# Feed-forward prologue: k weight split first, r weight in two pairs around the first half of the k product, v weight behind it, first chunk's mix by blocks

### What does this kernel compute?

```python
def ffn(x, W_r, W_k, W_v, mu_r, mu_k):          # on _layernorm(x)
    x_prev = jnp.concatenate([jnp.zeros((B, 1, C), x.dtype), x[:, :-1, :]], axis=1)
    xr = mu_r * x + (1.0 - mu_r) * x_prev
    xk = mu_k * x + (1.0 - mu_k) * x_prev
    r = jax.nn.sigmoid(jnp.einsum('btc,dc->btd', xr, W_r))
    k = jnp.einsum('btc,dc->btd', xk, W_k)
    k_act = jnp.square(jax.nn.relu(k))
    return r * jnp.einsum('btc,dc->btd', k_act, W_v)

x = x + 0.5 * ffn(_layernorm(x), ...)
x = x + attn(_layernorm(x), ...)                # selective scan, untouched here
x = x + 0.5 * ffn(_layernorm(x), ...)
```

### What was edited?

The loads are issued in the order x, k weight, mu, r weight, v weight, each weight with its own semaphore. The groups of k weight are turned ahead of chunk 0's tokens; two groups of r weight follow these, two more stand in the middle of the first k product, and v weight follows that product. VectorE splits v weight behind the second chunk's norm. The first chunk's shift, mix and high copy are done in four blocks with a semaphore each, and its low part in four subtractions.

```diff
--- before.py
+++ after.py
@@ -104,7 +104,8 @@
         ps_t = [ctx.enter_context(nc.psum_tensor(f"{name}_ps_t{n}", [P, 512], F32)) for n in range(2)]
 
         s_id = sem("ident_made")
-        s_w = sem("weights_loaded")
+        s_w = [sem(f"weight_loaded{n}") for n in range(3)]
+        s_mu = sem("mu_loaded")
         s_x = [sem(f"x_loaded{n}") for n in range(NX)]
         s_wt = sem("weight_transposed")
         s_wh = sem("weight_high_ready")
@@ -117,6 +118,8 @@
         s_tc = sem("xhT_ready")
         s_prev = sem("prev_column_ready")
         s_dsh = sem("dsh_ready")
+        s_dsh0 = sem("first_dsh_ready")
+        s_hi0 = sem("first_mix_high_ready")
         s_mk = sem("xk_mixed")
         s_mr = sem("xr_mixed")
         s_hi = sem("mix_high_ready")
@@ -143,6 +146,12 @@
         s_cen = sem("w_in_centred")
         block = ctx.enter_context(nc.Block())
 
+        W_ORDER = (1, 0, 2)
+
+        def groups(nth, of=range(NB)):
+
+            return [(NB * nth + o, W_ORDER[nth], o) for o in of]
+
         def over_chunks(eng, prologue, body):
 
             if prologue:
@@ -162,11 +171,12 @@
         @block.sync
         def _(sp):
             sp.dma_start(x[0][:, :, :], x_v[0]).then_inc(s_x[0], 16)
-            for n, w in enumerate((w_r, w_k, w_v)):
-                sp.dma_start(w_nat[n], w.rearrange("(o p) c -> p o c", p=P)).then_inc(s_w, 16)
+            sp.dma_start(w_nat[1], w_k.rearrange("(o p) c -> p o c", p=P)).then_inc(s_w[1], 16)
             for n, m in enumerate((mu_r, mu_k)):
                 sp.dma_start(mu[:, n, :], m.rearrange("(o p) -> p o", p=P),
-                             allow_slow_non_contiguous=True).then_inc(s_w, 16)
+                             allow_slow_non_contiguous=True).then_inc(s_mu, 16)
+            sp.dma_start(w_nat[0], w_r.rearrange("(o p) c -> p o c", p=P)).then_inc(s_w[0], 16)
+            sp.dma_start(w_nat[2], w_v.rearrange("(o p) c -> p o c", p=P)).then_inc(s_w[2], 16)
             for c in range(1, NX):
                 if c == NX - 1:
                     sp.wait_ge(s_wt, 3 * NB)
@@ -225,15 +235,20 @@
             def shift(i, slot):
                 pool.wait_ge(s_tc, NB * (i + 1))
                 pool.wait_ge(s_prev, i + 1)
-
-                if not (isinstance(i, int) and i == 0):
-                    pool.wait_ge(s_xr, i)
+                pool.wait_ge(s_xr, i)
                 nc.gpsimd.tensor_tensor(dsh[:, :, :], xhT[:, slot, :, 1:FT + 1], xhT[:, slot, :, 0:FT],
                                         ALU.subtract).then_inc(s_dsh, 1)
 
+            def first_shift():
+                pool.wait_ge(s_prev, 1)
+                for f in range(NB):
+                    pool.wait_ge(s_tc, f + 1)
+                    nc.gpsimd.tensor_tensor(dsh[:, f, :], xhT[:, 0, f, 1:FT + 1], xhT[:, 0, f, 0:FT],
+                                            ALU.subtract).then_inc(s_dsh0, 1)
+
             def prologue():
                 power(0, 0)
-                shift(0, 0)
+                first_shift()
                 power(0, 1)
                 shift(1, 1)
                 power(0, 2)
@@ -252,10 +267,15 @@
 
         @block.scalar
         def _(act):
-            def copy_weights():
-                for g in range(3 * NB):
+            def copy_weights(nth, of=range(NB)):
+                for g, n, o in groups(nth, of):
                     act.wait_ge(s_wt, g + 1)
-                    nc.scalar.activation(w_hi[:, g // NB, g % NB, :], ps_t[g % 2][:, :], ACT.Copy).then_inc(s_wh, 1)
+                    nc.scalar.activation(w_hi[:, n, o, :], ps_t[o % 2][:, :], ACT.Copy).then_inc(s_wh, 1)
+
+            def first_high_xk():
+                for f in range(NB):
+                    act.wait_ge(s_mk, f + 1)
+                    nc.scalar.activation(xk_hi[:, f, :], mix[:, f, :], ACT.Copy).then_inc(s_hi0, 1)
 
             def copy_xhT(i, slot, seq_start):
 
@@ -284,9 +304,9 @@
                 act.wait_ge(s_mr, NB * (i + 1))
                 nc.scalar.activation(xr_hi[:, :, :], mix[:, :, :], ACT.Copy).then_inc(s_hi, 1)
 
-            def copy_k(i):
-
-                for d in range(NB):
+            def copy_k(i, tiles=range(NB)):
+
+                for d in tiles:
                     act.wait_ge(s_kr, 2 * NB * i + d + 1)
                     nc.scalar.activation(ka[:, d, :], ps_kr[d % 2][:, :], ACT.Relu).then_inc(s_kre, 1)
                     act.wait_ge(s_kre, 2 * NB * i + d + 1)
@@ -304,11 +324,15 @@
 
             def prologue():
                 act.wait_ge(s_id, 3)
+                copy_weights(0)
                 copy_xhT(0, 0, True)
-                copy_weights()
-                high_xk(0)
+                first_high_xk()
+                copy_weights(1, range(2))
                 high_xr(0)
-                copy_k(0)
+                copy_k(0, range(2))
+                copy_weights(1, range(2, NB))
+                copy_k(0, range(2, NB))
+                copy_weights(2)
                 copy_xhT(1, 1, False)
                 high_xk(1)
                 copy_r(0, range(FJ))
@@ -366,7 +390,10 @@
 
             def mixed(i, slot, n, lo, hi, done, low):
 
-                dve.wait_ge(s_dsh, i + 1)
+                if isinstance(i, int) and i == 0:
+                    dve.wait_ge(s_dsh0, NB)
+                else:
+                    dve.wait_ge(s_dsh, i)
                 if n == 0:
                     dve.wait_ge(s_xk, i + 1)
                 elif not (isinstance(i, int) and i == 0):
@@ -374,7 +401,7 @@
                 for f in range(NB):
                     V.scalar_tensor_tensor(out=mix[:, f, :], in0=dsh[:, f, :], scalar=mu[:, n, f:f + 1],
                                            in1=xhT[:, slot, f, 0:FT], op0=ALU.mult, op1=ALU.add).then_inc(done, 1)
-                dve.wait_ge(s_hi, 2 * i + 2 - n)
+                dve.wait_ge(s_hi, 2 * i + 1 - n)
                 V.tensor_tensor(lo[:, :, :], mix[:, :, :], hi[:, :, :].bitcast(F32), ALU.subtract).then_inc(low, 1)
 
             def mixed_k(i, slot):
@@ -399,15 +426,31 @@
                         ins = V.tensor_tensor(w, w, ps_kr[c % 2][:, :], ALU.subtract)
                     ins.then_inc(s_cen, 1)
 
+            def split_weights(nth, of=range(NB)):
+                for g, n, o in groups(nth, of):
+                    dve.wait_ge(s_wh, g + 1)
+                    V.tensor_tensor(w_lo[:, n, o, :], ps_t[o % 2][:, :], w_hi[:, n, o, :].bitcast(F32),
+                                    ALU.subtract).then_inc(s_wc, 1)
+
+            def first_mixed_k():
+                dve.wait_ge(s_mu, 2 * 16)
+                for f in range(NB):
+                    dve.wait_ge(s_dsh0, f + 1)
+                    V.scalar_tensor_tensor(out=mix[:, f, :], in0=dsh[:, f, :], scalar=mu[:, 1, f:f + 1],
+                                           in1=xhT[:, 0, f, 0:FT], op0=ALU.mult, op1=ALU.add).then_inc(s_mk, 1)
+                for f in range(NB):
+                    dve.wait_ge(s_hi0, f + 1)
+                    ins = V.tensor_tensor(xk_lo[:, f, :], mix[:, f, :], xk_hi[:, f, :].bitcast(F32), ALU.subtract)
+                ins.then_inc(s_xk, 1)
+
             norm1(0, 0, 0, 1)
-            dve.wait_ge(s_w, 5 * 16)
-            for g in range(3 * NB):
-                dve.wait_ge(s_wh, g + 1)
-                V.tensor_tensor(w_lo[:, g // NB, g % NB, :], ps_t[g % 2][:, :],
-                                w_hi[:, g // NB, g % NB, :].bitcast(F32), ALU.subtract).then_inc(s_wc, 1)
-            mixed_k(0, 0)
+            split_weights(0)
+            first_mixed_k()
+            split_weights(1, range(2))
             mixed_r(0, 0)
+            split_weights(1, range(2, NB))
             norm1(1, 1, 1, 1)
+            split_weights(2)
             split_k(0)
             mixed_k(1, 1)
             norm1(2, 2, 2, 1)
@@ -455,16 +498,18 @@
         def _(pe):
             M = nc.tensor
 
-            def turn_weights():
-                for g in range(3 * NB):
-
-                    if g >= 2:
+            def turn_weights(nth, of=range(NB)):
+                for g, n, c in groups(nth, of):
+
+                    if c == 0:
+                        pe.wait_ge(s_w[n], 16)
+                    if c >= 2 or nth == 2:
                         pe.wait_ge(s_wc, g - 1)
-                    else:
-                        pe.wait_ge(s_tc, NB)
+                    elif nth == 1:
+                        pe.wait_ge(s_tc, NB - 1 + c)
                     for o in range(NB):
-                        ins = M.transpose(ps_t[g % 2][:, o * P:(o + 1) * P],
-                                          w_nat[g // NB][:, o, (g % NB) * P:(g % NB + 1) * P], ident[:, :])
+                        ins = M.transpose(ps_t[c % 2][:, o * P:(o + 1) * P],
+                                          w_nat[n][:, o, c * P:(c + 1) * P], ident[:, :])
                     ins.then_inc(s_wt, 1)
 
             def turn(i, src, ready, done, copied_before):
@@ -480,9 +525,11 @@
                 def bank(f):
                     if f >= 2:
```

(17 more changed lines are left out.)

### What does the profiler show before the change?

The page is one execution under the profiler, slowest core; times in us unless marked ns, Lnnn a source line. Parts: engine busy times, 40 slices in busy tenths (PEclk is TensorE's granted clock), DMA queues, the critical chain, the costliest instruction groups (busy, mean ns, idle before and its releaser), DMA issues. The chain is left out here.

```text
span 5605.3 us, 85023 instructions
## 1 busy us (share of the span) xinstructions
PE 5416.8 (97%) x23584; PEld 4379.3 (78%) x23584; DVE 4952.6 (88%) x8180; ACT 3483.7 (62%) x8814; POOL 4270.3 (76%) x2671
## 2 busy tenths in 40 slices
PE   7999989999999999999999999999999999979999
PEld 6777778887777778787878787777878878857777
DVE  6888789999999999999999999999999999966775
ACT  4444356676667666766666676666766676644443
POOL 2233279999999999999999999999999999931110
PEclk9999999999999999999999999999999999989999
DMA  3212221111111111111111111111111111121111
GB/s 85 90 67 90 79 102 35 47 56 55 51 42 42 42 43 42 43 42 43 46 43 43 45 52 50 58 46 43 42 43 42 43 42 43 46 94 57 56 52 45
DMA packets 140164, 298.66 MB, mean 53 GB/s; under 512 B 23424, under 2 KB 41888, under 8 KB 139680
## 3 DMA queue, kind: packets, MB, share of 16 engines
q1 hardware_dynamic: 139680, 293.09, 15.6%
HBM read 223.79 MB, written 69.27 MB: 52 GB/s over the span
## 5 line engine op out<-in xcount | busy, mean ns | idle before, releaser
L849 POOL TENSOR_TENSOR mx_dbu<-mx_bs,mx_du 128x1024 f32<-128x1024 f32 x1024 | 2415.6, 2359 | 41.4 <-POOL mx_du L842 31.1
L977 ACT ACTIVATE mx_ps_da<-mx_dl,mx_a 128x256 f32<-128x256 f32 x4096 | 1774.6, 464 | 72.3 <-DVE mx_hp L1056 37.8
L1056 DVE TENSOR_TENSOR_SCAN mx_hp<-mx_ps_da,mx_hst,mx_dbu 128x256 f32<-128x256 f32 x2048 | 1498.8, 732 | 0.3 <-ACT mx_ps_da L977 0.3
L1056 DVE TENSOR_TENSOR_SCAN mx_ps_da<-mx_ps_da,mx_hst,mx_dbu 128x256 f32<-128x256 f32 x2048 | 1416.7, 737 | 31.2 <-ACT mx_ps_da L977 24.5
L830 POOL TENSOR_TENSOR mx_hp<-mx_hp,mx_cs 128x512 f32<-128x512 f32 x1024 | 1304.3, 1274 | 4.1 <-ACT mx_hst L911 4.1
L1211 PE MATMUL mx_ps_y<-mx_hp,mx_ident 128*128 128x256 f32 x4096 | 1054.8, 380 | 0.0
L1202 PE MATMUL mx_ps_y<-mx_hc,mx_ident 128*128 128x256 f32 x4096 | 1051.2, 379 | 0.0
L1178 PE MATMUL mx_ps_m<-mx_u,mx_w_dt 128*128 128x256 f32 x4128 | 957.2, 386 | 35.1 <-issue 35.1
L1178 PEld LDWEIGHTS mx_ps_m<-mx_u,mx_w_dt 128*128 128x128 f32 x4128 | 799.2, 194 | 153.1 <-issue 40.4
L1211 PEld LDWEIGHTS mx_ps_y<-mx_hp,mx_ident 128*128 128x128 f32 x4096 | 774.1, 190 | 174.6 <-issue 60.4
L929 ACT ACTIVATE mx_hst<-mx_ps_da 128x2 f32<-128x2 f32 x1022 | 173.9, 170 | 1140.1 <-DVE mx_hc L1068 1114.2
(11 more groups left out here) (107 smaller groups left out, 6748.8 us busy)
## 6 DMA issues: line engine op xcount, KB each, us to landing
mx_bs<-bc_scratch SPq DMA_DIRECT2D x132, 512.0 KB, 3.7
mx_cs<-bc_scratch SPq DMA_DIRECT2D x132, 512.0 KB, 4.2
mx_hT<-hT_scratch SPq DMA_DIRECT2D x34, 518.0 KB, 4.0
hT_scratch<-f_h2T SPq DMA_DIRECT2D x16, 1024.0 KB, 5.6
mx_xo<-xs_scratch SPq DMA_DIRECT2D x32, 512.0 KB, 5.8
x_scratch<-mx_xo SPq DMA_DIRECT2D x32, 512.0 KB, 5.2
f_x<-x_scratch SPq DMA_DIRECT2D x16, 1024.0 KB, 5.6
out_dram<-f_x SPq DMA_DIRECT2D x16, 1024.0 KB, 4.3
```

The source lines that it names most:

```text
L849: G.tensor_tensor(dbu[:, n % NM], bs[:, g], bcast(du[:, b % 2, :], SG), ALU.mult).then_inc(s_m1, 1)
L977: ins = A.activation(ps_da[DA_BANK[p]][:, k, :], dl[:, b % NL, :], ACT.Exp, scale=a_sb[:, b, s:s + 1])
L1056: ins = V.tensor_tensor_scan(da if half == 0 else hp[:, n % NH, k, :], da, dbu[:, n % NM, s, :], hst[:, b, SG * g + s:SG * g + s + 1], ALU ...
```

### What were the times without the change?

| | |
|---|---|
| time, median of 3 | 5610.91 us (5607.39 to 5615.93) |
| profiled execution, its own time | 5607.14 us |
| its span | 5605.3 us |
| TensorE busy | 5416.8 us (97%) |
| VectorE busy | 4952.6 us (88%) |
| GpSimd busy | 4270.3 us (76%) |
| ScalarE busy | 3483.7 us (62%) |

### What did the forecast say?

TensorE, busy 97% of the span, was taken to bound the kernel, waiting in each feed-forward phase's prologue. Two prologue gains of 6 to 10 us each, likeliest 16 us together, gave 5595 us, range 5586 to 5606.

### Did it help?

The kernel needs nearly the same time, 0.21% less.

The changed kernel took 5596.06 us (median of 10, 5591.10 to 5600.51), the kernel before 5606.55 us beside it (median of 10). The medians lie 10.5 us apart. The ratio over all executions is 0.9979 with a 95% interval of 0.9971 to 0.9987: faster by 0.21%, 11.8 us of 5606.55. The forecast time was 5595 us.

A forecast was written before the change was run, and what follows sets the result against it.

The forecast's parts named there:

- The time and its sign: Whole kernel: 5595 us, likeliest gain 16 us or 0.3%; chance 0.78 of faster by over 0.2%, 0.18 within 0.2%.
- Main cause: Prologue of each feed-forward phase: TensorE waits for a chain through all other engines; reordering it gains 6 to 10 us each.
- the early start of the first k product is not the gain: First phase: k product starts 14 us earlier, but the second chunk's shift and the r product's restart set what follows.
- part of the lead goes back to r weight's second pair and v weight: Between k product and second chunk's transposes: these weights now stand there, VectorE splitting v weight only near 43 us.
- the second shift at 49 to 51 us: Second chunk's shift, first phase: 6 to 8 us earlier than 57.20 us, the r product's restart moving as much.
- the first chunk's mix by blocks: First prologue: xhT complete near 20.5 us; shift, mix and splits by blocks make xk ready near 25 us.
- the gap before the r product's restart shrinks below 2 us and the clock stays up: TensorE before the r product's restart: idle falls from 4.02 us; clock, granted at 0.74, may give 2 us more.
- The way to the other side: Both prologues: broken TensorE work keeps half clock, second chunk's chain ends later than 57 us; 5620 us, slower chance 0.04.

### Why was the prediction right, and where it was not?

**The time and its sign.** 5595 us was forecast, 5596.06 us was measured, and the forecast gain of about 16 us was 11.8 us. That the two times lie so close is in part luck: it owes 4.4 us to the kernel before, which took 5606.55 us in the larger sample and not the 5610.91 us that the forecast started from. The forecast gave 0.78 to faster by over 0.2%; the result, 0.21% with an interval of 0.13 to 0.29%, clears this bound by little and not beyond noise.

**Main cause.** TensorE's prologue waits for a chain of small steps on the other engines. Before, all twelve weight groups were split before the first mix, and the 3.60 us shift was hidden behind them. The change puts only k weight first, which alone would lay the shift, the mix and both halves of the mix's split bare, and it does those in four blocks that overlap. Only the two together gave a gain that can be told from noise. In phase one the second chunk's shift on GpSimd stands 8.9 us ahead of the restart of the r product in all four kernels of this table, so its place tells what arrives there (all us):

| kernel | second shift, phase one | second shift behind the first load, phase two | time | ratio (95% interval) |
|---|---|---|---|---|
| before | 57.20 | 55.9 | 5606.55 | |
| order of the weights alone | 55.62 | 56.1 | 5606.59 | 1.0003 (0.9994 to 1.0012) |
| blocks alone | 56.22 | 53.3 | 5604.70 | 0.9998 (0.9989 to 1.0007) |
| both, the change | 51.85 | 51.3 | 5596.06 | 0.9979 (0.9971 to 0.9987) |

The first k product starts 10.8 us behind the complete xhT (the first chunk's transposed tokens) with the new order alone and 6.1 us behind it with the blocks. Which of shift, high copy and low part gives how much of these 4.7 us was not tested one by one. In phase one the store of the first chunk is issued at 95.18 instead of 101.50 us, the last one 6.35 us earlier as well; phase two is 4.6 us shorter.

**That the early start of the first k product is not the gain.** Right. It started 12.5 us earlier (14 forecast), and only 5.35 us of that reached the second shift.

**That part of the lead goes back to r weight's second pair and v weight, which now stand between the first k product's start and the second chunk's transposes.** Right, and shown by taking both away. With v weight moved behind the second chunk's transposes the second shift came at 48.46 instead of 51.85 us and the kernel took 5590.65 us; with r weight's second pair moved up as well it came at 44.68 us and the kernel took 5583.32 us (ratio 0.9961, interval 0.9947 to 0.9975). Some 0.8 us of the last step came with the TensorE clock of that execution.

**The step that was mis-sized: the second shift at 49 to 51 us.** It came at 51.85 us, so each phase gained 6.3 and 4.6 us where 6 to 10 were forecast. One term that was short is the first chunk's mix by blocks, forecast to be ready near 25 us. xhT, the first chunk's transposed tokens, was complete at 20.17 us (20.5 forecast). At their undisturbed lengths the last shift block, the last mix block and the four low blocks would end at 20.17 + 1.04 + 0.74 + 2.48 = 24.4 us (an estimate from rows), but shift and mix slowed each other (below): the product started at 26.25 us and v weight's splits at 44.03 and not near 43 us. The other is the clock. The granted clock from 26 to 50 us was 0.78 (0.79 before), and v weight's last eight transposes took 1.97 us, where eight took 1.04 us earlier in the same prologue. From the start of the second chunk's transposes to its shift 4.46 us passed, against 3.20 us in the run with both weights moved away, where eight took 1.09 and 1.15 us. At the full clock the shift would have come about 1.3 us earlier, at 50.6 us and inside the range (an estimate); neither share was tested by itself.

**The step that failed: the gap before the r product's restart shrinks below 2 us and the clock stays up.** In phase one the gap was 3.77 us, against 4.02 us before, in phase two 4.91 against 5.44 us. The restart waits for the second chunk's shift, its mix, ScalarE's copy of it and behind that ScalarE's eviction of the first r tile, 8.92 us from the start of the shift in both kernels (66.12 - 57.20, 60.77 - 51.85). The first two r tiles, which fill this time, start behind the same transposes that the shift waits for, so they moved forward with it (56.24 to 50.79 us) and the gap stayed. The forecast named nothing that would have filled it. The granted clock still fell. From 60 to 70 us it was 0.83, against 0.74 before; in both kernels this stretch holds the restart. The last two r tiles took 68.03 - 60.77 = 7.3 us and not 74.36 - 66.12 = 8.2 us, so 1 us of the expected 2 came, but by a shorter slow stretch; in phase two these tiles took 7.26 us, 7.29 us before, and nothing came. A gap under 2 us did go with the full clock: where v weight's transposes were put around the first r tile, the gap in phase one was 1.62 us and the clock was 1.00 over the 30 us from 50 us on. In phase two of the same kernel the gap was 3.23 us, and the matmuls behind it ran at half clock (0.63 us each) for 5 us.

```profile
50.00:80.00 30.00, 28.13 (x132) 22.49 (x132) 23.82 (x40) 9.74 (x14) 5.48 (x3) 1.00 0.50 80
```

**The way to the other side** (half clock through both prologues, the second chunk's chain ending later than before) did not occur: the granted clock from 26 to 50 us was 0.78 against 0.79, and the second shift came earlier in both phases, by 5.35 and by 55.9 - 51.3 = 4.6 us after the phase's first load.

### What carries over to other kernels?

Moving work out of the way of the first product is worth only what arrives at the next meeting point of the engines; follow the lead from event to event (here 12.5, 7.7, 5.2, 5.35 us) and read at each loss whose queue took it. A step that is hidden behind other work (the 3.6 us shift) becomes bare when that work is moved, and then cutting it into blocks pays, though in phase one it paid nothing where it stood. Deferred work goes where its engine would otherwise wait, not ahead of the chain that was to be freed: v weight moved from ahead of the second chunk's transposes to behind them brought the second shift 3.4 us forward.

### What did the runs show of the hardware that was not expected?

Elementwise work of GpSimd and VectorE on f32 tiles slowed each other when both ran by blocks. The view of one source line gives minimum, median and maximum in ns. First the shift's blocks in the kernel before with only the blocks added, where VectorE waits meanwhile, then shift and mix of the changed kernel:

```profile
L239 POOL TENSOR_TENSOR mx_w_in<-f_xhT x4: 1037/1042/1042, 14.4 to 17.4; 128x512 f32<-128x512 f32 x4
```

```profile
L246 POOL TENSOR_TENSOR mx_w_in<-f_xhT x4: 1036/1262/1490, 17.7 to 21.1; 128x512 f32<-128x512 f32 x4
...
L439 DVE SCALAR_TENSOR_TENSOR mx_w_in<-mx_w_in,f_mu,f_xhT x4: 740/1474/1525, 18.8 to 23.0; 128x512 f32<-128x512 f32 x4
```

A mix block of 0.74 us took 1.47 us beside the shift, and four of them 4.98 us instead of 2.73 us. The Trainium skill, "SBUF — State Buffer", section "Who interferes with whom", says that a VectorE instruction with two SBUF inputs contends with a GpSimd instruction that reads SBUF. The trace agrees: both are slowed, the shift's blocks from 1.04 us to between 1.26 (median) and 1.49 us. The Trainium skill, "SBUF — State Buffer", section "SBUF: two separate sides", calls the shared pair an exclusive lock held for a whole instruction. One behind another the eight blocks would need 4 x 1.04 + 4 x 0.74 = 7.1 us by their lengths here, and they were done in 23.79 - 17.65 = 6.1 us, so the instructions as the profile shows them partly overlapped. That does not speak against a lock on their reads: 2048 columns took 3.60 us and 512 took 1.04 us, so some 0.19 us of each shift block is a fixed part (an estimate), 0.8 us in four, and if only such parts overlapped the eight would need 6.3 us.

The loop's chunks in phase one are not all equally long, and the length goes with the TensorE clock: the sixth to eighth store of the changed kernel stand at 295.75, 336.11 and 377.42 us; over the first of these chunks, 40.4 us, the granted clock was 1.00, over the second, 41.3 us, it was 0.96. The kernel before shows the same two lengths at 302.05, 342.41 and 383.72 us, with the same clocks. The kernel with v weight moved, which lost 2.5 us of its lead in this loop, had one more of the long chunks there, and one of 35.7 us at 0.95 where the change has 34.2 us at 1.00. What makes the clock fall there is not shown.

Single executions of one kernel spread over some 10 us (5591.10 to 5600.51 us for the changed one), about as much as the change is worth. In the six traces the mixer, which no edit touched, took between 4264.3 and 4272.1 us. So positions counted from the start of a phase, beside medians of many executions, carry the argument, and not single times.
